# Making the next chunk's first gate parts at groups 13, 15 and 17 of the convolution stage, in place of 6, 9 and 12

**Trace summary.** The page is one execution under the profiler, slowest core; times in us unless marked ns, Lnnn a source line. Parts: engine busy times, 40 slices in busy tenths (PEclk is TensorE's granted clock), DMA queues, the critical chain, the costliest instruction groups (busy, mean ns, idle before and its releaser), DMA issues.

```text
span 673.9 us, 13881 instructions; the slowest of 8 cores (668.2 to 673.9 us)
## 1 busy us (share of the span) xinstructions
PE 620.3 (92%) x4848; PEld 591.7 (88%) x4848; DVE 463.6 (69%) x1014; ACT 449.2 (67%) x977; POOL 403.8 (60%) x465
## 2 busy tenths in 40 slices
PE   2829898999999999999999999999999999899898
PEld 2328898899989999899989999899989999899887
DVE  8830475768775577778775577678775677688775
ACT  8405776678866666678876666588866766388453
POOL 1230499646466599556376599466375699366354
PEclk9957999999999999999999999999999999999999
DMA  7937700110167500100267500100267200000023
GB/s 197 244 85 139 173 1 2 29 46 1 24 193 237 186 33 1 50 26 1 57 192 231 191 2 1 50 25 2 82 179 231 92 1 1 1 2 1 1 110 138
DMA packets 40252, 54.93 MB, mean 82 GB/s; under 512 B 17766, under 2 KB 29760, under 8 KB 39728
## 3 DMA queue, kind: packets, MB, share of 16 engines
q1 hardware_dynamic: 40064, 51.16, 26.7%
q10 hardware_dynamic: 120, 2.89, 1.8%
HBM read 37.11 MB, written 16.93 MB: 80 GB/s over the span
## 4 chain that ended last, share of the span: by engine, by line
PE 72%; DVE 10%; ACT 5%; POOL 5%; DMA 4%; issue 3%; SPq 1%; DVEq 0%; POOLq 0%; ACTq 0%
PE ps L963 10%; PE ps L792 7%; PE ps L878 6%; PE ps L879 6%; PE ps L880 6%; PE ps L834 5%; PE ps L839 5%; PE ps L835 5%; PE ps L836 5%; PE ps L856 4%; DMA kdram<-z 3%; PE ps L820 3%; PE ps L936 3%; PE ps L811 3%; PE ps L895 3%
## 5 line engine op out<-in xcount | busy, mean ns | idle before, releaser
L494 POOL TENSOR_TENSOR gates<-G,gates 64x256 fp32r<-64x256 f32 x168 | 119.8, 713 | 79.8 <-ACT gates L608 73.0
L515 POOL TENSOR_TENSOR x<-x,turn 100x322 f32<-100x322 f32 x124 | 154.0, 1263 | 19.6 <-DVE turn L1267 19.1
L542 POOL TENSOR_TENSOR parts<-turn,parts 128x400 fp32r<-128x400 f32 (+1 forms) x84 | 85.6, 1026 | 62.2 <-ACT parts L697 61.6
L1267 DVE TENSOR_TENSOR turn<-ps,turn 100x322 f32<-100x322 f32 x128 | 63.1, 494 | 62.0 <-ACT turn L617 60.6
L617 ACT ACTIVATE turn<-ps 100x322 f32<-100x322 f32 x128 | 56.2, 440 | 66.9 <-PE ps L839 66.3
L878 PE MATMUL ps<-gates,parts 128*100 128x256 f32 x324 | 95.3, 294 | 1.8 <-DVE x L1330 1.2
L879 PE MATMUL ps<-gates,parts 128*100 128x256 f32 x324 | 90.9, 280 | 0.0
L880 PE MATMUL ps<-gates,parts 128*100 128x256 f32 x324 | 90.8, 280 | 0.0
L792 PE MATMUL ps<-toep,xring 128*100 128x128 f32 x542 | 70.5, 285 | 18.6 <-DMA toep<-kdram 17.2
L834 PE MATMUL ps<-Wh,parts 128*100 128x322 f32 x256 | 83.7, 327 | 1.3 <-DVE turn L1267 0.8
L792 PEld LDWEIGHTS ps<-toep,xring 128*100 128x100 f32 x542 | 65.0, 176 | 20.5 <-issue 17.7
(11 more groups left out here) (157 smaller groups left out, 1589.6 us busy)
## 6 DMA issues: line engine op xcount, KB each, us to landing
out_dram<-turn SPq DMA_DIRECT2D x80, 200.0 KB, 2.7
xring<-in_xc_dram SPq DMA_DIRECT2D x30, 400.0 KB, 4.0
x<-in_xt_dram SPq DMA_DIRECT2D x60, 192.0 KB
x<-in_xt_dram ACTq DMA_DIRECT2D x1, 2712.0 KB
toep<-kdram SPq DMA_DIRECT2D x8, 224.0 KB, 6.3
xring<-in_xc_dram SPq DMA_DIRECT2D x7, 200.0 KB, 4.8
G<-in_xc_dram SPq DMA_DIRECT2D x1, 1400.0 KB, 29.0
turn<-in_xc_dram SPq DMA_DIRECT2D x1, 1250.0 KB, 31.4
```

The costliest lines, as they stand in the source:

```text
L494: pool.tensor_tensor(gates[r, GL + at:GL + at + n, r], G[r, GP * g:GP * g + n, :], gates[r, GH + at:GH + at + n, r].bitcast(F32), ALU.subt ...
L515: pool.tensor_tensor(dst, dst, glu[s % 2][0:TK].rearrange("p c f -> p f c"), ALU.add).then_inc(residual_added, 1)
```

**Old kernel.**

| what | value |
| --- | --- |
| time, median of 3 runs | 676.44 us (675.17 to 677.36) |
| the profiled execution's own time | 675.73 us |
| its span, slowest core | 673.9 us (cores: 668.2 to 673.9) |
| PE busy | 620.3 us, 92% |
| DVE, ACT, POOL busy | 69%, 67%, 60% |
| gate high parts (L608 ACT) | 168 instructions, 67.4 us, mean 401 ns |
| gate low parts (L494 POOL) | 168 instructions, 119.8 us, mean 713 ns |
| convolution's low parts (L542 POOL) | 84 instructions, 85.6 us, mean 1026 ns |
| shares of the chain that ended last | PE 72%, DVE 10%, ACT 5%, POOL 5%, DMA 4% |

**Reference program.**

```python
b, c, f, t = x.shape                                  # 8, 64, 161, 400
u = x.transpose(0, 3, 1, 2).reshape(b * t, c, f)
y = _s4d(u, ...)       # long convolution over the 64 channels, GELU, Wout, gated linear unit
x = y.reshape(b, t, c, f).transpose(0, 2, 3, 1) + x
g = jax.nn.sigmoid(_conv2d(_layernorm(x, w0, b0), Wg, bg, 0))     # 1x1
x = _conv2d(x, Wi, bi, 0)                                         # 1x1
y = _conv2d(_layernorm(x * g, w1, b1), Wc, bc, 1)                 # 3 taps over f
return y
```

**Change tried.** The list of groups behind which the pieces are made is another; ScalarE and GpSimd both read it. Nothing else differs.

```diff
-GATE_AT = (6, 9, 12)
+GATE_AT = (13, 15, 17)
```

**Forecast.** Early convolution steps were taken as bound by the VectorE, ScalarE and GpSimd chain feeding TensorE. Moving the gate pieces gains 1.06 us per chunk, 3.2 over three, less 0.5 for stores: 673.7 us, range 671.2 to 676.0.

**Outcome.** The edit hardly moved the run time (-0.42%).

| what | before | after |
| --- | --- | --- |
| time, median of 6 runs each | 676.32 us | 673.06 us |
| ratio, 95% interval | | 0.9958 [0.9944, 0.9971] |
| span of the profiled execution, slowest core | 673.9 us | 671.1 us |
| VectorE busy | 463.6 us | 461.4 us |
| group 6's to group 12's low part, 8 cores, first three chunks | 11.16 to 11.20 us | 10.10 to 10.44 us, mean 10.14 |

Medians leave out the one execution in which four cores were granted a clock of 0.83 (730.78 us). The last two rows of the table are read on GpSimd's timeline of each core: from the start of group 6's low part to the start of group 12's, and from there to GpSimd's first instruction of the next mixing stage. They cut the convolution stage at the place where the pieces used to end.

The account below looks back on a forecast made before the run.

Parts of the forecast that it names:

- The six steps go at the last chunk's pace, 1.06 us less per chunk: Convolution stage, groups 6 to 12 on GpSimd: 11.19 us falls to 10.13 without gate pieces, 3.2 us over three chunks.
- The pieces cost because they are extra work on the chain of VectorE, ScalarE and GpSimd: Early convolution steps: this chain feeds TensorE, and two GpSimd gate pieces of 1.55 us each lengthen six steps.
- The wait for late evacuations, 1.5 us: Convolution stage, 188 to 209 us: TensorE waits 1.5 us for VectorE's late evacuations, part of the delay reaching it.
- Nothing is added in the late steps: Steps with next chunk's state-space products: a 1.55 us piece overruns one 1.27 us gap by 0.28, but two steps hold it.
- 0.5 us taken off, since a faster start leaves the stores less time: Early convolution steps: stores already hold VectorE back by 0.9 us, so 0.5 us is deducted from the gain.
- The sum, 673.7 us: Whole kernel: predicted time after 3.2 us gained over three chunks less 0.5 us for stores; range 671.2 to 676.0.

**Why the prediction was right in size and wrong on the mechanism.**

The main cause of the measured 3.3 us: in the convolution stage VectorE normalizes each even group four steps ahead. With gate pieces behind groups 6 and 9, GpSimd ran without a pause just when VectorE normalized groups 12 and 14, and the two instructions took 1.35 and 0.80 us in place of 0.54, each ending 0.28 to 0.29 us after the end of the GpSimd instruction that it met. The evacuations of the results queued behind them, and TensorE waited for those. With the pieces behind 13, 15 and 17 both take 0.54 us, and the six steps, from GpSimd's low part of group 6 to that of group 12, fall from 11.2 to 10.1 us in each of three chunks. With one piece put back behind group 6, group 12's normalization alone took 1.33 us again, and the six steps were longer by the same 0.79 us. With the two normalizations in a form that GpSimd does not hold (the one that also writes a sum, 0.74 us wherever it stood), early and late pieces gave the same 10.55 us.

- *The six steps go at the last chunk's pace, 1.06 us less per chunk.* Right: 10.12 us measured, 10.13 forecast. The last chunk has no gate pieces and so was a ready-made run of the change; it gave the size without the mechanism.
- *The pieces cost because they are extra work on the chain of VectorE, ScalarE and GpSimd.* This step failed. ScalarE's part costs nothing: with its high parts left behind 6, 9 and 12 and GpSimd's low parts moved alone, the kernel took 671.87 us, ratio 0.9944 [0.9925, 0.9964]. Nor is it GpSimd's own 1.55 us a piece: with the pieces early but the two normalizations on ScalarE, the six steps took about 10.0 us (mean 10.11). (GpSimd's work counts where VectorE has less to do: with the two normalizations on ScalarE and the pieces late, the steps took 9.61.) What the pieces cost was the time that they added to VectorE's two normalizations, 1.07 us per chunk. The wait for late evacuations, 1.5 us, was read correctly; why the evacuations were late was not asked, and two rows of VectorE's timeline would have said so. The trace of before thus held the mechanism, in durations, not in waits.
- *Nothing is added in the late steps.* Right: GpSimd caught up within two groups of each and waited 0.18 us for ScalarE again behind the second and third. But the hold itself had not gone: the piece behind group 13 met the normalization of group 18, which took 0.79 to 0.81 us in 18 of 24 stages, against 0.54 in all before. It cost nothing there: from the start of that normalization to GpSimd's first instruction of the next mixing stage passed 14.15 to 14.20 us, held or not.
- *0.5 us taken off, since a faster start leaves the stores less time.* Right in the mean: the stretch from group 12 to the end of the stage went from 18.11 to 18.30 us over eight cores and three chunks, 0.6 us in all. All of it came ahead of group 18's normalization: between group 12's low part and that, VectorE waited 1.37 us for stores in the mean, against 0.36 before. That 0.5 was so near is luck, as it was not worked out. It falls unevenly: 18.18, 18.07 and 18.09 us on the core that was slowest in the profiled run, 19.23 us in one chunk of another. In that chunk, VectorE's evacuation waited for a store and TensorE for that evacuation (timelines of VectorE and TensorE after, core 1):

```profile
208.97 0.57 DVE L1234 TENSOR_TENSOR turn<-ps,obias 128x400 f32<-128x400 f32 x1 [2.31 <-DMA out_dram<-turn]
```

```profile
209.69 0.42 PE L963 MATMUL ps<-parts,Wself_h 128*128 128x400 f32 x1 [0.91 <-DVE turn L1234]
```

- *The sum, 673.7 us.* Measured 673.06 us. The time fell by 3.3 us, with an interval from 2.0 to 3.8, so it does not tell whether the 0.5 us of the stores reached the slowest core.

The hold is told by the durations above. The Trainium skill, SBUF — State Buffer, section "Who interferes with whom", gives a rule that fits it: VectorE shares a pair of ports with GpSimd, an instruction in a two-port mode needs it whole, whoever issues first keeps it for the whole instruction, and tensor_scalar can enter such a mode except in the form that also writes its accumulator. The traces agree that the plain form waits for the whole of GpSimd's instruction, 1.35 us beside back-to-back work, and that the accumulating form in the same position does not, 0.74 us. Who issued first they leave open there: the two starts lie 0.01 us apart (199.70 for VectorE and 199.71 for GpSimd). That ports are what is shared, no row shows.

**What to carry to other kernels.**

Where an instruction of one engine has more than one duration for one shape, ask what ran beside it: a hold shows as a longer instruction, not as a wait, and the wait turns up one engine further on. When GpSimd has work that can be put anywhere, put it where the VectorE instructions that it prolongs (here the normalization, in place in SBUF; the evacuations from PSUM took 0.55 to 0.58 us throughout) are not on the path that TensorE waits for. The free time of GpSimd alone does not tell. A stage that exists once with and once without the work to be moved gives the size of the move before anything is built.

**What the runs showed of the hardware that was not expected.**

- The same normalization (100 x 512, fp32, in place in SBUF) took 0.54 us where GpSimd had a gap or less than 0.25 us of its instruction left, 0.59 to 0.82 us where they overlapped in part, and 1.29 to 1.35 us where GpSimd's 1.05 us instruction began with it and another followed. The hold runs both ways: the GpSimd instruction that followed took 1.20 to 1.22 us in place of 1.05.
- The form with an accumulator takes 0.73 to 0.74 us wherever it stands: slower than the free plain form, faster than the held one.
- With two of VectorE's normalizations gone from the early steps, these took 9.6 us in place of 10.1, yet the kernel was no faster (672.77 us), as the stretch behind them grew to 18.47 us in the mean. From the normalization of group 18 on, the stretch took 14.16 to 14.20 us on every core, as before; the growth lies ahead of it, where VectorE waited 1.53 us for stores in the mean, against 0.36 in the kernel before.
